# Attention with transposed scores: keys on partitions, the row maximum added by a matmul, row sums over four tiles at once

**Profiler page.** How to read it: one execution, slowest core, us unless ns; L and a number is a source line. 1 busy time by engine, 2 the same in 40 slices (tenths; PEclk the granted TensorE clock), 3 DMA queues, 4 the chain that set the end, 5 groups by cost and what they waited for, 6 DMA issues and landing times.

```text
span 4379.0 us, 81526 instructions
## 1 busy us (share of the span) xinstructions
PE 4322.7 (99%) x27264; PEld 3818.0 (87%) x27264; DVE 3138.6 (72%) x4544; ACT 2902.3 (66%) x5393; POOL 1658.9 (38%) x1226
## 2 busy tenths in 40 slices
PE   7999999999999999999999999999999999999999
PEld 6888888888888888888888888888888888888888
DVE  7777777677776767767777676777777767677666
ACT  5676666666666666666666666666666666666665
POOL 2343433334333333433344333443334333343331
PEclk9999999999999999999999999999999999999999
DMA  6213232332323223232232332323323232232223
GB/s 201 82 51 92 88 104 83 90 92 83 107 78 93 88 85 104 78 102 85 87 95 87 93 92 83 97 85 93 96 80 100 85 102 80 87 98 87 73 83 102
DMA packets 168207, 402.28 MB, mean 92 GB/s; under 512 B 21969, under 2 KB 31441, under 8 KB 167761
## 3 DMA queue, kind: packets, MB, share of 16 engines
q1 hardware_dynamic: 167760, 396.59, 29.8%
HBM read 253.37 MB, written 42.47 MB: 68 GB/s over the span
## 4 chain that ended last, share of the span: by engine, by line
PE 95%; DVE 3%; issue 1%; ACT 0%; DMA 0%; POOL 0%; DVEq 0%; SPq 0%; POOLq 0%
PE ps_f L503 30%; PE ps_o L587 22%; PE ps_s L570 21%; PE ps_t L557 20%; PE ps_o L547 1%; DVE pt_lo L808 1%; DVE nmax L802 0%; DVE gn_a L888 0%; DVE gn_c L890 0%; DVE gvar L886 0%; PE ps_s L653 0%; DVE gvar L884 0%; PE ps_s L503 0%; PE ps_o L594 0%; DMA R<-x 0%
## 5 line engine op out<-in xcount | busy, mean ns | idle before, releaser
L802 DVE TENSOR_REDUCE nmax<-ps_s 128x1 f32<-128x1024 f32 x1024 | 1253.1, 1224 | 1156.9 <-PE ps_s L570 1120.0
L691 ACT CAST pt_hi<-ps_t 128x512 fp32r<-128x512 f32 x2048 | 1103.6, 590 | 1307.1 <-PE ps_t L557 1305.9
L808 DVE TENSOR_TENSOR pt_lo<-ps_t,pt_hi 128x512 fp32r<-128x512 f32 x2048 | 1310.0, 681 | 8.3 <-ACT pt_hi L691 4.6
L682 ACT ACTIVATE prob<-ps_s,nmax 128x1024 f32<-128x1024 f32 x1024 | 1152.4, 1125 | 90.6 <-DVE nmax L802 60.6
L570 PE MATMUL ps_s<-K,Q 128*128 128x512 f32 x4096 | 1140.1, 400 | 7.2 <-issue 5.3
L557 PEld LDWEIGHTS ps_t<-ident,prob 128*128 128x128 f32 x8192 | 952.7, 140 | 169.4 <-DVE pt_lo L808 37.2
L557 PE MATMUL ps_t<-ident,prob 128*128 128x128 f32 x8192 | 1068.6, 273 | 16.6 <-DVE pt_lo L808 15.1
L587 PE MATMUL ps_o<-pt_hi,V 128*128 128x256 f32 x4096 | 1044.3, 293 | 3.2 <-DVE U L822 2.1
L503 PE MATMUL ps_f<-h_hi,w_ring 128*128 128x512 f32 x3024 | 1034.1, 403 | 0.8 <-issue 0.8
L587 PE MATMUL ps_o<-pt_lo,V 128*128 128x256 f32 x4096 | 1002.0, 283 | 0.0
L570 PEld LDWEIGHTS ps_s<-K,Q 128*128 128x128 f32 x4096 | 730.8, 189 | 137.1 <-issue 10.7
(11 more groups left out here) (96 smaller groups left out, 2853.4 us busy)
## 6 DMA issues: line engine op xcount, KB each, us to landing
w_ring<-w_scr SPq DMA_DIRECT2D x251, 512.0 KB, 3.6
K<-K SPq DMA_DIRECT2D x256, 256.0 KB, 3.7
x_t<-x SPq DMA_DIRECT2D x64, 512.0 KB, 4.5
Q<-kq SPq DMA_DIRECT2D x256, 128.0 KB, 2.3
R<-r_scr SPq DMA_DIRECT2D x128, 256.0 KB, 3.8
res<-x SPq DMA_DIRECT2D x120, 256.0 KB, 3.3
out<-res SPq DMA_DIRECT2D x120, 256.0 KB, 2.0
U<-x SPq DMA_DIRECT2D x16, 512.0 KB, 5.3
```

Of the source, the lines that this page charges most:

```text
L682: nc.scalar.activation(prob[:, i % 2, :], ps_s[:, i % 2, :], ACT.Exp, bias=nmax[:, i % 2:i % 2 + 1], accum_out=rsum[:, par, i:i + 1]).then ...
L691: nc.scalar.copy(pt_half(pt_hi, i, half), ps_t_half(half)).then_inc(pt_hi_done, 1)
L802: nc.vector.tensor_reduce(nmax[:, i % 2:i % 2 + 1], ps_s[:, i % 2, :], AX, ALU.max, negate=True).then_inc(max_done, 1)
L808: nc.vector.tensor_tensor(pt_half(pt_lo, i, half), ps_t_half(half), as32(pt_half(pt_hi, i, half)), ALU.subtract).then_inc(pt_lo_done, 1)
```

**Old kernel.**

| | before |
|---|---|
| median of three runs | 4382.07 us |
| span of the profiled execution | 4379.0 us |
| TensorE busy | 4322.7 us, 99% |
| VectorE busy | 3138.6 us, 72% |
| ScalarE busy | 2902.3 us, 66% |
| GpSimd busy | 1658.9 us, 38% |
| instructions | 81526 |

**Task.**

```python
N, Cc, H, W = x.shape            # 16, 512, 32, 32
S = H * W                        # 1024
h = _group_norm(x, norm_w, norm_b)
qkv = jnp.einsum('nchw,oc->nohw', h, qkv_w) + qkv_b[None, :, None, None]
q, k, v = jnp.split(qkv, 3, axis=1)
q = q.reshape(N, NUM_HEADS, HEAD_DIM, S)      # 8 heads of 64
k = k.reshape(N, NUM_HEADS, HEAD_DIM, S)
v = v.reshape(N, NUM_HEADS, HEAD_DIM, S)
attn = jnp.einsum('nhds,nhdt->nhst', q, k) * scale
attn = jax.nn.softmax(attn, axis=-1)
out = jnp.einsum('nhst,nhdt->nhds', attn, v)
out = out.reshape(N, Cc, H, W)
out = jnp.einsum('nchw,oc->nohw', out, proj_w) + proj_b[None, :, None, None]
return out + x
```

**Modification.**

`prob` is a ring of nine slots. Queries are taken in halves of 512. A unit is a tile of 128 keys by 512 queries of both heads, again 16 to a pair. Scores come out with keys on partitions, so that the exponential is already in the layout that PV needs, and there is no transpose of P. Each head's contraction has 64 rows, head 0 in partitions 0 to 63 and head 1 in 64 to 127. The maximum over keys is now across partitions; a second product of the hi parts alone, with queries on partitions, gives it 12 units ahead. It is reduced, negated, transposed, put into a row of `m_row` by eight DMAs, and added to the scores by a fourth matmul. Row sums: VectorE adds four units at a time, then the partial sum and the other four, and TensorE sums over partitions with a column of ones. The subtraction for the lo part of P moves to GpSimd; the split of q and k moves from GpSimd to ScalarE and VectorE, and their copies by DMA go.

```diff
-        prob = sb("prob", [P128, 2, S])
+        prob = sb("prob", [P128, RING, 2, HALF])
-        ps_s = ctx.enter_context(nc.psum_tensor("ps_s", [P128, 2, S], fp32))
-        ps_t = ctx.enter_context(nc.psum_tensor("ps_t", [P128, S], fp32))
-        ps_o = ctx.enter_context(nc.psum_tensor("ps_o", [P128, HALF], fp32))
-        ps_f = ctx.enter_context(nc.psum_tensor("ps_f", [P128, HALF], fp32))
+        ps_s = ctx.enter_context(nc.psum_tensor("ps_s", [P128, 2, HALF], fp32))
+        ps_x = ctx.enter_context(nc.psum_tensor("ps_x", [P128, 2, HALF], fp32))
+        ps_o = ctx.enter_context(nc.psum_tensor("ps_o", [P128, 2, HALF], fp32))
+        ps_f = ctx.enter_context(nc.psum_tensor("ps_f", [P128, 2, HALF], fp32))
...
             def scores(P, par, i):
-                hd, t = i // ST, i % ST
-                for half in range(2):
-                    for hl in range(2):
-                        last = nc.tensor.matmul(ps_s[:, i % 2, half * HALF:(half + 1) * HALF],
-                                                Q[:, par, hd, t * P128:(t + 1) * P128],
-                                                K[:, par, hd, hl, half * HALF:(half + 1) * HALF],
-                                                start=(hl == 0), stop=(hl == 1))
+                hs, t = i // ST, i % ST
+                if t == 0:
+                    pe.wait_ge(m_in, 16 * ST * (2 * P + hs + 1))
...
+                terms = [(QK[:, par, k, t * P128:(t + 1) * P128], QK[:, par, q, half_cols(hs)])
+                         for k, q in ((KH, QH), (KL, QH), (KH, QL))] + [(pick[:], m_row[:, hs, :])]
+                for j, (still, moving) in enumerate(terms):
+                    for hd in range(2):
+                        rows = slice(hd * D, (hd + 1) * D)
+                        last = nc.tensor.matmul(ps_s[:, hd, :], still[rows, :], moving[rows, :], start=(j == 0), stop=(j == 3))
                 last.then_inc(scores_done, 1)
...
+            def xprod(P, par, x):
+                hs, th, tile = x // 8, x // 4 % 2, x % 4
...
+                if x > 0 or not at_start(P):
+                    pe.wait_ge(xmax_done, P * UNITS + x)
+                for hd in range(2):
+                    rows = slice(hd * D, (hd + 1) * D)
+                    cols = slice((hs * QT + tile) * P128, (hs * QT + tile + 1) * P128)
+                    last = nc.tensor.matmul(ps_x[:, hd, :], QK[rows, par, QH, cols], QK[rows, par, KH, half_cols(th)],
+                                            start=True, stop=True)
+                last.then_inc(xprod_done, 1)
...
+            def pv(P, par, i):
+                t = i % ST
+                H = 2 * P + i // ST
+                pe.wait_ge(p_lo_done, P * UNITS + i + 1)
...
+                for hd in range(2):
+                    if t == 0 and not at_start(H):
+                        pe.wait_ge(o_add_done, 2 * H - 1 + hd)
+                    for j, p in enumerate((p_hi, p_lo)):
+                        last = nc.tensor.matmul(ps_o[:, hd, :], V[:, par, t, hd, :], p[:, i % 2, hd, :],
+                                                start=(t == 0 and j == 0), stop=(t == ST - 1 and j == 1))
+                last.then_inc(pv_done, 1)
...
+            def exp_unit(P, i):
...
+                nc.scalar.activation(prob[:, ring_slot(t)], ps_s[:], ACT.Exp).then_inc(exp_done, 1)
+            def p_hi_unit(P, i):
...
+                nc.scalar.copy(p_hi[:, i % 2], prob[:, ring_slot(i % ST)]).then_inc(p_hi_done, 1)
...
+            def xmax(P, x):
...
+                nc.vector.tensor_reduce(x_max[:, :, tile, th], ps_x[:], AX, ALU.max).then_inc(xmax_done, 1)
+            def copy_max(H, bank):
...
+                nc.vector.tensor_copy(m_T[:], ps_f[0:ST, bank, P128:2 * P128]).then_inc(mcopy_done, 1)
+            def sum_first(H, k):
...
+                flat = prob[:].rearrange("p r h s -> p r (h s)")
+                nc.vector.tensor_reduce(flat[:, ACC, cols], flat[:, 0:ACC, cols].rearrange("p r s -> p s r"), AX, ALU.add
+                                        ).then_inc(sum_done, 1)
+            def sum_second(H, k):
...
+                nc.vector.tensor_reduce(total[:].rearrange("p h s -> p (h s)")[:, cols],
+                                        flat[:, ACC:, cols].rearrange("p r s -> p s r"), AX, ALU.add).then_inc(sum_done, 1)
...
+            def place_max(H, hs):
+                sp.wait_ge(mcopy_done, H + 1)
+                for j in range(ST):
+                    hd, t = j // QT, j % QT
+                    sp.dma_start(m_row[hd * D:hd * D + 1, hs, t * P128:(t + 1) * P128].bitcast(fp32), m_T[j:j + 1, :].bitcast(fp32)
+                                 ).then_inc(m_in, 16)
...
+            def p_lo_unit(P, i):
...
+                nc.gpsimd.tensor_tensor(p_lo[:, i % 2], prob[:, ring_slot(i % ST)], p_hi[:, i % 2].bitcast(fp32),
+                                        ALU.subtract).then_inc(p_lo_done, 1)
```

More of the change, by code:

```diff
@@ L66, in found @@
[L66 to L85, removed]
@@ L88, in vt_at @@
-def vt_at(q, has_next):
[L90 to L110, removed]
+LEAD = 12
@@ new lines @@
+QH, QL, KH, KL = range(4)
+RING = ST + 1
+ACC = 4
+PIECE = 256
+KQ_AT = {15: (2, 0), 1: (1, 1), 3: (1, 2), 5: (1, 3)}
+V_AT = {7: 0, 9: 1}
+PROJ_AT = {11: 0, 13: 1}
+PROJ_3_LAST = {49: 6, 51: 7}
+VT_AT = {10: 0, 2: 1}
+GN_MEAN_AT, GN_VAR_AT = 16, 24
+STAT_AT = [7, 9, 11, 13]
+NORM_AT = [31, 33, 35, 41]
+X_AT = {12: 2, 37: 3}
+H_HI_AT = {43: (0, 1), 44: (2, 3)}
+H_LO_AT = {43: 0, 44: 1, 45: 2, 46: 3}
+A_AT = {0: 0, 1: 1, 2: 2, 10: 3}
+A_AT_LAST = {53: 0, 55: 1, 59: 2}
+PREP_AT = [1, 3, 5, 7, 9, 11, 13, 15]
@@ new lines, in chunk_at @@
+def chunk_at(q, has_prev, has_next):
+    m, i = q // UNITS, q % UNITS
+    if not has_next and q in PROJ_3_LAST:
+        return ("proj", PROJ_3_LAST[q])
+    if i in KQ_AT:
+        ahead, idx = KQ_AT[i]
+        return ("kq", m + ahead, idx) if has_next or m + ahead < PAIRS else None
+    if i in V_AT:
+        return ("v", m + 1, V_AT[i]) if has_next or m + 1 < PAIRS else None
+    if i in PROJ_AT and has_prev and (has_next or m < PAIRS - 1):
+        return ("proj", 2 * m + PROJ_AT[i])
+    return None
@@ new lines, in chunk_bank, with a_at, kv_loads, q_loads @@
+def chunk_bank(q):
+    return (q - 1) // 2 % 2
+def a_at(q, has_prev, has_next):
+    if has_prev and q in A_AT:
+        return A_AT[q] - PAIRS
+    return None if has_next else A_AT_LAST.get(q)
+def vt_at(q, has_next):
+    m, i = q // UNITS, q % UNITS
+    if i == 10 and (has_next or m + 1 < PAIRS):
+        return m + 1, 0
+    return (m, 1) if i == 2 else None
+def kv_loads(P, v):
+    return 2 * P - 1 + v
+def q_loads(n, j):
+    return j if isinstance(n, int) and n == 0 else 8 * n + 2 * j - 5
@@ L113, in build, with proj_loads @@
+def proj_loads(n, p, has_next):
+    return 8 * n - 2 + 2 * p - (not has_next and p == PAIRS - 1)
 def build(nc, x, wqkvT, bqkv, wpT, bp, gnw, gnb, ident_in, avg_in, out):
@@ L220, in build @@
         w_in = [sem(f"w_in{i}") for i in range(WRING)]
-        k_copied = sem("k_copied")
-        q_moved = [sem(f"q_moved{i}") for i in range(2)]
         x_in = [sem(f"x_in{i}") for i in range(KT)]
+        m_in = sem("m_in")
         r_out = sem("r_out")
@@ L497, in in_stage, with three_passes @@
                 return lambda wh, k: w_stage(b)[:, wh * HALF + k * P128:wh * HALF + (k + 1) * P128]
-            def three_passes(w, hi, lo, cols, bank=ps_f[:]):
-                steps = [(k, wh, mov) for k in range(KT) for wh, mov in ((0, hi), (0, lo), (1, hi))]
-                for j, (k, wh, mov) in enumerate(steps):
-                    last = nc.tensor.matmul(bank, w(wh, k), mov[:, k, cols], start=(j == 0), stop=(j == len(steps) - 1))
-                return last
+            def three_passes(w, hi, lo, cols, bank, ks):
+                for k in ks:
+                    for j, (wh, mov) in enumerate(((0, hi), (0, lo), (1, hi))):
+                        last = nc.tensor.matmul(bank, w(wh, k), mov[:, k, cols], start=(k == 0 and j == 0),
+                                                stop=(k == KT - 1 and j == 2))
+                return last
@@ L535, in group_average @@
-            def group_average(m, step):
-                pe.wait_ge(gn_done, 2 * m + 1 + step)
-                o_free[0] = (gn_read, 2 * m + 1 + step)
-                nc.tensor.matmul(ps_o[:, GW:GW + KT], avg[:], gsum[:], start=True, stop=True).then_inc(gavg_done, 1)
-            def transpose_v(P, piece):
-                pe.wait_ge(qkv32_done, P * CHUNKS + 3 + piece // 2)
-                o_free[0] = (v_lo_done, P * PIECES + piece + 1)
-                for j in range(2):
-                    t = 2 * piece + j
-                    last = nc.tensor.transpose(ps_o[:, GW + j * P128:GW + (j + 1) * P128], v32[:, t * P128:(t + 1) * P128], ident[:])
-                last.then_inc(vtrans_done, 1)
@@ L550, in transpose_p @@
-            def transpose_p(P, i):
-                for half in range(2):
-                    if i > 0 or not (isinstance(P, int) and P == 0):
```

(175 more changed lines are left out.)

836 lines of the change are left out of this document (380 added, 456 removed).

**Outcome.** New time over old: 1.576, so slower.

The kernel after the change takes 6906.66 us (median of four, 6897.15 to 6909.5) against 4382.39 us: a ratio of 1.576, 95% interval 1.574 to 1.578. The prediction was 4,070 us with a range to 4,650 us. The change makes the kernel slower by 2,524 us.

What follows compares the result with a forecast made beforehand. The prediction took TensorE to bound the kernel: 3.6 us per unit, or 3,690 us. Stalls of 2 to 3 us per half made about 3.9 us per unit; with 70 us for start and end, 4,070 us, range 3,880 to 4,650.

Steps and rivals of the forecast that it cites:

- 70 us for start and end: At the start and end of the whole kernel: 70 us added to the time of the units.
- The stall: TensorE waiting for the next half's maxima, which must land two units later: 2 to 3 us per half.
- TensorE needs 3.6 us per unit, or 3,690 us: TensorE's matmuls per unit: scores 0.9, extra pass 0.225, PV 0.9, projections 1.28, small matmuls about 0.3 us.
- the 1.28 that I had taken from a rounded share of the chain: TensorE's projections: 1.28 us per unit, from their 30% of the chain of waits.
- the likeliest case of the prediction: Whole kernel bound by TensorE without P transposes: 4,070 us; faster was given 0.62.
- If the half-height matmuls of the two heads run side by side ...: TensorE's scores: parallel half-height matmuls keep them at 0.9 us per unit, the extra pass adding 0.225 us.
- the other case: TensorE's half-height matmuls run one after another: five times 0.225 us more per unit, about 4,900 us; no chance of its own.
- The way to a slower kernel: VectorE's sums take half as long again or more: 66 us or more per pair, about 4,450 us; slower overall 0.35.

**Why the prediction was wrong.**

The kernel is slower mainly because TensorE stands still at the banks of `ps_f`: 1,616 of its 1,791 us of idle time are 399 waits for a small VectorE instruction to empty a bank, and the granted clock is lower after such pauses. With only those instructions moved ahead of the maximum and the sum in VectorE's order, and the hi part of V ahead of the exponential on ScalarE, nothing else changed, the kernel took 5027.3 instead of 6906.7 us.

The forecast of 4,070 us was made of 3,690 us of TensorE's work, some 310 us of stall and 70 us for start and end. In the kernel as measured the work is about 4,240 us (an estimate from undisturbed units), the standing still 1,791 us, and the other 870 us of TensorE's busy time are start and end and the lower clock.

- *The stall: the maxima pass a transpose, a VectorE copy behind other work, and eight DMAs that must land two units later, 2 to 3 us per half.* This is the step that failed. The prediction saw the queued copy, but placed the stall at the scores, where the DMAs land. They land in 1.7 us, and TensorE's matmuls wait for them 0.3 us in the whole run. TensorE stands still at the bank in which the maxima are transposed, and again where the same banks hold the reciprocals and V: 427 us until the maxima are copied, 481 us for the reciprocals, 584 us for V and 124 us for the group norm. Together that is 12.6 us per half. I had looked at how long the maxima take to arrive at the scores, and not at who holds the bank. The prediction says nothing about the two banks of `ps_f`: in the change they serve projections and five kinds of small products in turn, and the full diff shows both the alternation and VectorE's order.
- *No price for the clock.* A pause of 3.5 us was followed by 4.5 us at a granted clock of 0.50 instead of 1.00 (1.2 instead of 2.4 GHz), so that matmuls stood 0.43 instead of 0.23 us apart. TensorE's busy time grew by 790 us with, by the estimate above, no more work to do at full clock. With only the reciprocal, the two copies and the group-norm reads moved ahead the kernel took 5641.5 us: idle time fell by 849 us and busy time by another 415 us, about half as much again as the pauses themselves. The Trainium skill's TensorE: Matmul & The Clock Gate, under Why this matters for your kernels, advises against idle gaps of TensorE between bursts because the clock falls back; the trace agrees, with 1.00 before the pause and 0.50 after it.
- *TensorE needs 3.6 us per unit, or 3,690 us.* Sized too low by half a microsecond. An undisturbed unit takes 3.86 us, and with the matmuls for the sums and the V transposes about 4.14 us, 4,240 us in all, against 4.13 us for a tile before. By terms: scores 1.04 instead of 0.9 us, the hi-only product 0.32 instead of 0.225, a half chunk 1.50 instead of the 1.28 that I had taken from a rounded share of the chain, PV 1.00 instead of 0.9; the small matmuls were about as counted (0.28 us). The steps between half-height and full-height matmuls, about 0.1 us each, were left out. All this took up what the removal of the transposes gave (0.79 us a tile in the trace of before). So as the change stood there was nothing to win even without pauses: the likeliest case of the prediction did not exist.
- *"If the half-height matmuls of the two heads run side by side ..."* They do. With both heads' scores put in the same half of the partitions, the kernel with the reads moved ahead and contiguous additions went from 4948.3 to 5716.0 us. The price of 4,900 us that the prediction set on the other case is 3,690 + 70 + 1,150 us, which leaves out the stall that the forecast holds.
- *The way to a slower kernel: sums at a hop of 4 KB, VectorE 66 us per pair, 4,450 us.* The size was right: 1.97 and 2.43 us a sum, VectorE busy 65.5 us per pair. The consequence was not: VectorE was busy for 61% of the span and set no rate. Replacing the sums by contiguous additions, with the order left, took the kernel from 6906.7 to 6460.8 us; with the reads moved ahead first, from 5027.3 to 4948.3 us. The 4,450 us is not worked out either: 66 us for 64 pairs is 4,224 us, and 4,294 us with start and end. That this case was named and the kernel did get slower is no merit of it: the sums only lengthened pauses that had another cause.

**What to carry to other kernels.**

Where an engine with a fixed order reuses a PSUM bank, look up in the other engine's program order what stands ahead of the instruction that empties it; a 0.2 us copy behind 3 us of work, some of which starts only after the same unit's matmuls, was a pause of 3.5 us, and places of this kind made 399 pauses here. Put the reads that free a bank first and the work with slack after them. Price a TensorE pause at more than its length (about one and a half times here), and before a rewrite that removes one kind of matmul, add up the new list with times between starts read from the timeline, the small matmuls and the changes of shape included.

**What the runs showed of the hardware.**

- Half-height matmuls in different halves of the partitions start about together even when the program gives all of one half first: eight take 1.04 us in either order, and nearly 2 us when they stand in one half. With the reads moved ahead and contiguous additions, the kernel took 4948.3 us with the heads in turn, 4956.2 us with one head first and 5716.0 us with both in one half. The Trainium skill's TensorE: Matmul & The Clock Gate, under The mechanism, says that matmuls start and end in program order; the trace of the run that gives one head first shows otherwise, since the last matmul of head 0, the fourth of eight in the program, starts at 3036.78 us beside the last of head 1 and behind the six products, three of them of head 1, of which the first starts at 3035.97 us.
- A VectorE reduction whose reads hop 4 KB at every element takes 1.97 us for 1,024 elements, against 1.22 us for a maximum over 1,024 elements from PSUM. The Trainium skill's Vector Engine (DVE) Microarchitecture Reference, under Measured stream behaviour on trn2, gives 1.73 ns per column for a two-source operation of which one source hops so, and 1.054 without hops; the ratio of 1.64 is near the 1.61 here, though the reduction has one source.
- Additions with two SBUF operands and GpSimd's subtractions lengthen each other. In the kernel with the reads moved ahead and contiguous additions, the 35 additions that overlap no tensor operation of GpSimd take 1.22 us, the 861 others 1.51 us on average and up to 3.4 us. A subtraction beside no addition takes 2.42 us there, beside one 2.78 us; in the kernel after the change, which has no additions, it took 2.38 us. In the timeline an addition ends about 1 us after the h_lo subtraction beside it, and the next subtraction is long (3.38 us from 3017.20):

```profile
3014.85 2.39 POOL L1113 TENSOR_TENSOR h_lo<-U,h_hi 128x1024 fp32r<-128x1024 f32 x1
...
3015.09 3.23 DVE L872 TENSOR_TENSOR prob<-prob 128x1024 f32<-128x1024 f32 x1
```

  The Trainium skill's SBUF — State Buffer, under Who interferes with whom, says that a VectorE instruction with two SBUF inputs contends with a GpSimd instruction that reads SBUF, and the trace agrees. It may be one reason why the shorter sums brought so little once the reads stood first; no run takes the contention away and leaves the rest, so that is not shown.
